# A graph network's second layer: its node stage as a pipeline of two tiles, with the third layer's neighbour weight applied before the gather

### Which function is being tuned?

```python
# second layer, per node (y comes from a scan over the sorted nodes)
h_local = elu((agg + x.reshape(n, NH, FOUT)).reshape(n, NH * FOUT) + gat_b)
h_local = _layer_norm(h_local, ln_local_g, ln_local_b)
h_attn = _layer_norm(x + y[inv], ln_global_g, ln_global_b)
gate = sigmoid(h_local @ wl.T + h_attn @ wg.T)
h = gate * h_local + (1.0 - gate) * h_attn
ff = relu(h @ ff1_w.T + ff1_b) @ ff2_w.T + ff2_b
layer1 = _layer_norm(h + ff, ln2_g, ln2_b)
# third layer
seg_sum = segment_sum(nodes[senders], receivers)
h_neigh = seg_sum / maximum(counts, 1.0)[:, None]
h = concatenate((nodes, h_neigh), axis=1)
layer2 = h @ W_left + b_left + nodes @ W_right
# between the layers
x = _layernorm(x + layer1); x = _layernorm(x + layer2)
```

### What was edited?

`layer1_nodes` works on units of two tiles (25 units, the last of one tile). In iteration i, unit i is at its start, unit i-1 at the gate, i-2 at the feed-forward, i-3 at the second norm and i-4 at the output, and all loops are unrolled. ELU minus its constant is computed as min(exp(a), 1) + relu(a) on a sum that PE forms in PSUM; the four norms take 1/sqrt as exp(-0.5 ln(var + eps)); ScalarE applies three of the norms and, on the transposed rows, the gain and shift of two; the sigmoid is exp(-ln(1 + exp(-x))); the biases and h are added by PE. The output rows are multiplied by the lower half of `W_left` (`low`), and the products are the table of the next edge pass. `layer2_nodes` loses its own product with that weight.

Of `layer1_nodes` the diff shows what is added and what is kept; the lines taken out are in the listing above, and empty lines and some declarations are left out.

```diff
@@ -1625,201 +1625,410 @@
+PAIR_TILES = [(lo, min(2, T - lo)) for lo in range(0, T, 2)]
+NU = len(PAIR_TILES)
+class Norm:
+    def __init__(self, st, name, eps):
+        self.eps = eps
+        self.s6, self.mv = st.sb(f"{name}_s6", [P, 2, 2, 6]), st.sb(f"{name}_mv", [P, 2, 2, 2])
+        self.log, self.rstd, self.less = (st.sb(f"{name}_{x}", [P, 2, 2]) for x in ("log", "rstd", "less"))
+        self.seen, self.logged, self.rooted, self.set = (st.sem(f"{name}_{x}") for x in ("seen", "logged", "rooted", "set"))
+    def stats(self, link, u, rows, n):
+        dve, b = link.eng, u % 2
+        for i in range(n):
+            link.n += 1
+            dve.bn_stats(self.s6[:, b, i, :], rows[:, i, :]).then_inc(link.sem, 1)
+        dve.wait_ge(link.sem, link.n)
+        for i in range(n):
+            dve.bn_aggr(self.mv[:, b, i, :], self.s6[:, b, i, :]).then_inc(self.seen, 1)
+    def root(self, act, u, n, free):
+        b = u % 2
+        act.wait_ge(self.seen, 2 * u + n)
+        if u >= 2:
+            act.wait_ge(free, u - 1)
+        act.activation(self.log[:, b, 0:n], self.mv[:, b, 0:n, 1], ACT.Ln, bias=self.eps[:, 0:1]).then_inc(self.logged, 1)
+        act.wait_ge(self.logged, u + 1)
+        act.activation(self.rstd[:, b, 0:n], self.log[:, b, 0:n], ACT.Exp, scale=-0.5).then_inc(self.rooted, 1)
+    def offset(self, pool, u, n, free):
+        b = u % 2
+        pool.wait_ge(self.rooted, u + 1)
+        if u >= 2:
+            pool.wait_ge(free, u - 1)
+        for i in range(n):
+            last = pool.tensor_scalar(self.less[:, b, i:i + 1], self.mv[:, b, i, 0:1], -1.0, self.rstd[:, b, i:i + 1], ALU.mult, ALU.mult)
+        last.then_inc(self.set, 1)
+    def scale(self, act, u, to, rows, n, done):
+        b = u % 2
+        act.wait_ge(self.set, u + 1)
+        for i in range(n):
+            last = act.activation(to[:, i, :], rows[:, i, :], ACT.Identity, scale=self.rstd[:, b, i:i + 1], bias=self.less[:, b, i:i + 1])
+        last.then_inc(done, 1)
+def layer1_nodes(nc, c, acc, xr, rden, rank_i, y_seq, w, w_next, table):
     with Stage(nc, "node1") as st:
...
         FF = 2 * D
         MF = FF // P
+        RING = 4
         wl, wg = st.sb("wl", [P, KD, D]), st.sb("wg", [P, KD, D])
         f1, f2, f1b = st.sb("f1", [P, KD, FF]), st.sb("f2", [P, MF, D]), st.sb("f1b", [P, MF])
...
+        cols = {n: st.sb(n, [P, KD]) for n in ("ln_local_g", "ln_local_b", "ln_global_g", "ln_global_b")}
+        wide = {n: st.sb(n, [P, D]) for n in ("ln2_g", "ln2_b")}
+        gat_b, ff2_b = st.sb("gat_b", [1, 2, D]), st.sb("ff2_b", [1, D])
+        yg = st.sb("yg", [P, RING, 2, D])
+        sc, e, r, z, hl, hg, s = (st.sb(x, [P, 2, 2, D]) for x in ("sc", "e", "r", "z", "hl", "hg", "s"))
+        lT, gT, gate, hT = (st.sb(x, [P, 2, KD, 2, P]) for x in ("lT", "gT", "gate", "hT"))
+        rT = st.sb("rT", [P, 2, MF, 2, P])
+        p_a, p_l, p_g = st.ps("p_a", [P, 2, D]), st.ps("p_l", [P, KD, 2, P]), st.ps("p_g", [P, KD, 2, P])
+        p_gate = st.ps("p_gate", [P, KD, 2, P])
+        p_f = [st.ps(f"p_f{i}", [P, 2, 2, P]) for i in range(2)]
+        p_s, p_y = (st.ps(x, [P, 2, D]) for x in ("p_s", "p_y"))
+        low, xT = st.sb("low", [P, KD, D]), st.sb("xT", [P, 2, KD, 2, P])
...
+        y_got = [st.sem(f"y_got{i}") for i in range(RING)]
+        eps = st.sb("eps", [P, 1])
+        local, glob, second, last_norm = (Norm(st, x, eps) for x in ("local", "glob", "second", "last"))
+        loads = 6 + len(cols) + len(wide) + 3
+        def units(i, *lags):
+            return [i - lag if 0 <= i - lag < NU else None for lag in lags]
         with nc.Block() as block:
             @block.sync
             def _(sp):
+                col = lambda v: v.rearrange("(k p) -> p k", p=P)
                 for dst, src in ((wl[:, :, :], halves_of(w["wlT"])), (wg[:, :, :], halves_of(w["wgT"])),
...
+                                 (low[:, :, :], w_next), (f1[:, :, :], halves_of(w["ff1_wT"])), (f2[:, :, :], w["ff2_wT"].rearrange("(k p) n -> p k n", p=P))):
                     sp.dma_start(dst, src).then_inc(weights, 16)
...
+                sp.dma_start(f1b[:, :], col(w["ff1_b"]), allow_slow_non_contiguous=True).then_inc(weights, 16)
...
+                for u in range(0, NU, 4):
+                    end = min(u + 4, NU)
+                    at = slice(2 * u, min(2 * end, T))
+                    sp.wait_ge(x_taken, end)
+                    sp.dma_start(tiles_of(table)[:, at, :], acc[:, at, 0:D]).then_inc(kept, 16)
+                sp.wait_ge(kept, 16 * -(-NU // 4))
             @block.gpsimd
             def _(pool):
...
+                def gather(u):
+                    lo, n = PAIR_TILES[u]
+                    if u >= RING:
+                        pool.wait_ge(hg_set, u - RING + 1)
+                    for i in range(n):
+                        pool.indirect_dma_start(out=yg[:, u % RING, i, :], out_offset=None, in_=y_seq,
+                                                in_offset=bass.IndirectOffsetOnAxis(ap=rank_i[:, lo + i:lo + i + 1], axis=0)).then_inc(y_got[u % RING], 16)
+                for u in range(RING - 1):
+                    gather(u)
+                for i in range(NU + 3):
+                    now, one, three, later = units(i, 0, 1, 3, 1 - RING)
+                    if one is not None:
+                        local.offset(pool, one, PAIR_TILES[one][1], hl_set)
+                    if three is not None:
+                        second.offset(pool, three, PAIR_TILES[three][1], s_set)
+                    if now is not None:
+                        glob.offset(pool, now, PAIR_TILES[now][1], hg_set)
+                    if later is not None:
+                        gather(later)
             @block.scalar
             def _(act):
...
+                def parts(u):
+                    lo, n = PAIR_TILES[u]
+                    return u % 2, lo, n
+                def scale_global(u):
+                    b, _, n = parts(u)
+                    if u >= 2:
+                        act.wait_ge(g_turned, u - 1)
+                    glob.scale(act, u, hg[:, b, :, :], yg[:, u % RING, :, :], n, hg_set)
+                def scale_local(u):
+                    b, _, n = parts(u)
+                    if u >= 2:
+                        act.wait_ge(l_turned, u - 1)
+                    local.scale(act, u, hl[:, b, :, :], z[:, b, :, :], n, hl_set)
+                def move(u, turned, moved, to, p, gain, shift):
+                    b, _, n = parts(u)
+                    act.wait_ge(turned, u + 1)
+                    if u >= 2:
+                        act.wait_ge(h_set, u - 1)
+                    for k in range(KD):
+                        last = act.activation(to[:, b, k, 0:n, :], p[:, k, 0:n, :], ACT.Identity, scale=gain[:, k:k + 1], bias=shift[:, k:k + 1])
+                    last.then_inc(moved, 1)
+                def scale_second(u):
+                    b, _, n = parts(u)
+                    if u >= 2:
+                        act.wait_ge(out_set, u - 1)
+                    second.scale(act, u, s[:, b, :, :], p_s, n, s_set)
+                def elu(u):
+                    b, _, n = parts(u)
+                    act.wait_ge(a_made, u + 1)
+                    if u >= 2:
+                        act.wait_ge(local.seen, 2 * u - 2)
+                    act.activation(e[:, b, 0:n, :], p_a[:, 0:n, :], ACT.Exp).then_inc(e_set, 1)
+                    act.activation(r[:, b, 0:n, :], p_a[:, 0:n, :], ACT.Relu).then_inc(e_set, 1)
+                def gates(u):
+                    b, _, n = parts(u)
+                    act.wait_ge(gated, u + 1)
+                    if u >= 2:
+                        act.wait_ge(h_set, u - 1)
+                    x = gate[:, b, :, 0:n, :]
+                    act.activation(x, p_gate[:, :, 0:n, :], ACT.Exp, scale=-1.0).then_inc(gate_part, 1)
+                    act.wait_ge(gate_part, 2 * u + 1)
+                    act.activation(x, x, ACT.Ln, bias=c.ones[:, 0:1]).then_inc(gate_part, 1)
+                    act.wait_ge(gate_part, 2 * u + 2)
+                    act.activation(x, x, ACT.Exp, scale=-1.0).then_inc(gate_set, 1)
+                def feed(u):
+                    b, _, n = parts(u)
+                    if u >= 2:
+                        act.wait_ge(s_made, u - 1)
+                    for m in range(MF):
+                        act.wait_ge(f_made, u * 2 + m // 2 + 1)
+                        act.activation(rT[:, b, m, 0:n, :], p_f[m // 2][:, m % 2, 0:n, :], ACT.Relu, bias=f1b[:, m:m + 1]).then_inc(f_set, 1)
+                def move_out(u):
+                    b, _, n = parts(u)
+                    act.wait_ge(x_turned, u + 1)
+                    if u >= 2:
+                        act.wait_ge(x_made, u - 1)
+                    act.activation(xT[:, b, :, 0:n, :], p_g[:, :, 0:n, :], ACT.Copy).then_inc(x_moved, 1)
+                def take_out(u):
+                    _, lo, n = parts(u)
+                    act.wait_ge(x_made, u + 1)
```

(284 more changed lines are left out.)

117 lines of the change are left out of this document (removed).

### What did one profiled run look like?

The page is one execution under the profiler, slowest core; times in us unless marked ns, Lnnn a source line. Parts: engine busy times, 40 slices in busy tenths (PEclk is TensorE's granted clock), DMA queues, the critical chain, the costliest instruction groups (busy, mean ns, idle before and its releaser), DMA issues. The chain is left out here.

```text
span 8777.8 us, 111367 instructions
## 1 busy us (share of the span) xinstructions
PE 5217.7 (59%) x16913; PEld 3418.7 (39%) x16914; DVE 5857.5 (67%) x11845; ACT 3431.2 (39%) x10745; POOL 5893.3 (67%) x5946
## 2 busy tenths in 40 slices
PE   0033155656576776577775656666667777677775
PEld 0021044445232333344443444444445444445443
DVE  9989644445699999766666864444446666655556
ACT  0001033333444444588883210000048888533333
POOL 4777777776788888577772117777427777377775
PEclk9999977777777777777777878778877777777777
DMA  1021133333100000344551003333225555354444
GB/s 31 1 20 39 50 105 105 105 105 111 41 10 10 14 10 8 92 133 132 132 132 51 25 29 105 105 105 105 75 80 133 133 133 133 93 134 131 130 130 118
DMA packets 383968, 731.14 MB, mean 83 GB/s; under 512 B 137089, under 2 KB 205074, under 8 KB 383186
## 3 DMA queue, kind: packets, MB, share of 16 engines
q0 software_dynamic: 254432, 564.71, 24.1%
q1 hardware_dynamic: 129394, 164.96, 6.7%
HBM read 672.47 MB, written 56.81 MB: 83 GB/s over the span
## 5 line engine op out<-in xcount | busy, mean ns | idle before, releaser
L730 POOL DMA_INDIRECT pass_g<-tab,pass_stage x3328 | 3167.6, 952 | 1190.8 <-issue 1009.7
L751 PE MATMUL pass_agg<-pass_msg,pass_oh 128*128 128x260 f32 (+2 forms) x6656 | 2519.5, 545 | 725.9 <-ACT pass_msg L692 521.6
L813 DVE TENSOR_TENSOR acc<-acc,pass_agg 128x260 f32 (+2 forms) x4160 | 1762.8, 424 | 1528.5 <-PE pass_agg L751 1090.4
L751 PEld LDWEIGHTS pass_agg<-pass_msg,pass_oh 128*128 128x128 f32 x6656 | 1711.0, 273 | 1409.4 <-ACT pass_msg L692 483.7
L692 ACT ACTIVATE pass_msg<-pass_g,pass_msg 128x64 f32<-128x64 f32 (+1 forms) x7488 | 1954.0, 351 | 10.1
L161 POOL DMA_INDIRECT by_dst<-mamba_spay,mamba_sidx x782 | 1022.3, 1307 | 255.4 <-issue 228.0
L730 POOL DMA_INDIRECT pass_g<-table,pass_stage x832 | 786.6, 945 | 269.2 <-issue 253.1
L199 POOL DMA_INDIRECT by_src<-place_spay,place_sidx x782 | 750.5, 960 | 309.8 <-issue 237.8
L751 PE MATMUL pass_agg<-pass_g,pass_oh 128*128 128x258 f32 x1664 | 562.2, 510 | 402.0 <-DMA pass_g<-tab,pass_stage 381.8
L739 PE MATMUL pass_ed<-pass_edb,pass_ohT 128*128 x2520 | 340.8, 185 | 772.7 <-issue 679.0
L1274 PE MATMUL mamba_pY<-mamba_hC,ident 128*128 128x448 f32 x896 | 535.2, 733 | 352.4 <-DVE mamba_hC L1564 352.3
(11 more groups left out here) (322 smaller groups left out, 6283.5 us busy)
## 6 DMA issues: line engine op xcount, KB each, us to landing
pass_row<-local_rows SPq DMA_DIRECT2D x318, 256.0 KB, 3.6
pass_g<-tab,pass_stage POOLq DMA_INDIRECT x3328
pass_g<-table,pass_stage POOLq DMA_INDIRECT x832
tab<-acc SPq DMA_DIRECT2D x14, 910.0 KB, 4.3
by_src<-place_spay,place_sidx POOLq DMA_INDIRECT x782
by_dst<-mamba_spay,mamba_sidx POOLq DMA_INDIRECT x782
tab<-acc SPq DMA_DIRECT2D x7, 899.5 KB
place_x_in<-in_x_dram SPq DMA_DIRECT2D x7, 896.0 KB, 5.2
```

Of the source, the lines that this page charges most:

```text
L730: pool.indirect_dma_start(out=g[:, k, j, 0:gw], out_offset=None, in_=table, in_offset=bass.IndirectOffsetOnAxis(ap=stage[:, k, j:j + 1], a ...
L751: pe.matmul(p_agg[j % 4][:, 0:mw], oh[:, k, j, :], msg[:, k % MD, j, 0:mw], start=True, stop=True).then_inc(agg, 1)
L813: dve.tensor_tensor(acc[:, tid, 0:mw], acc[:, tid, 0:mw], p_agg[j % 4][:, 0:mw], ALU.add).then_inc(added, 1)
```

### How long did it take before?

| | before |
|---|---|
| median time of 3 runs | 8774.0 us (8772.69 to 8775.37) |
| profiled execution, time and span | 8779.48 us, span 8777.8 us |
| PE busy | 5217.7 us (59%) |
| DVE busy | 5857.5 us (67%) |
| ACT busy | 3431.2 us (39%) |
| POOL busy | 5893.3 us (67%) |
| mean granted TensorE clock | 0.784 of full speed |

### What was predicted before the run?

The busiest engine, ACT, was to set the second layer's node stage's pace. 8774 us plus 150 for that stage minus 105 for the third layer's stage gave about 8820 us, range 8740 to 8890.

### What happened to the run time?

Slower: a run takes 1.4% more time than it did.

The changed kernel takes 8897.01 us (median of 4 runs, 8893.28 to 8900.97) against 8773.35 us: the ratio is 1.0141, 95% interval 1.0123 to 1.0158. It is slower by 124 us, where 46 us were forecast and 8890 us was the upper bound.

What follows compares the result with a forecast made beforehand.

Steps and rivals of the forecast that it cites:

- The third layer's stage: Third layer's stage, 198.0 us before: without the neighbour product it resembles an 88 us stage, so 105 us come off.
- The table loads: Second layer's node stage, on ACT: a load at each change between Ln and Exp, ten a unit, 12.8 us.
- the term for waits: Second layer's node stage: 50 us of PE waits inside units, 16 for weights, 40 for filling and draining.
- errors in the waits: Second layer's node stage: the forecast's caveat that errors in its estimated waits could turn the small sum; no size given.
- 10 us of matmuls at the high clock and 19 at the low one: PE's matmul work per unit in the second layer's node stage: 10 us at the high clock, 19 at the low.
- the sum for ACT: Second layer's node stage: ACT needs about 25 us a unit, 24.5 units 612 us; with waits near 720 us.
- The named way to the other side: Second layer's node stage: one set serves Ln and Exp, 320 us of loads vanish, near 8540 us; chance one in ten.
- A reading that was off: Second layer's node stage before the change: DVE, busy 412.05 us, waits for the gate and the feed-forward products.

### Why the prediction failed in size

The direction was right, for a part of the right reason; the rise was 124 us where 46 were forecast. The change lengthened the second layer's node stage by 227.4 us (568.96 to 796.38) and shortened the third layer's by 111.4 (201.27 to 89.84). The forecast had 150 and 105.

- **The third layer's stage.** It was forecast to lose 105 us, by likeness with a stage that had no neighbour product; it lost 111.4. Right.
- **The table loads.** A load of ScalarE's function table (ACT is ScalarE) was expected at every change between Ln and Exp: ten a unit of two tiles, counted from a Ln in another stage. 250 loads of 1283 ns came, 320.8 us, and ACT was busy 622.17 us where 612 were forecast. Right. With one load of 1283 ns placed by hand the same 125 Lns and 175 Exps ran without another.
- **The step that failed is the term for waits.** The stage was to be ACT's work plus 50 us of waits for PE (TensorE), 16 for the weights and 40 for filling and draining, 106 in all; beside ACT's work it measured 174 us (796.38 less 622.17). ACT's waits for two products of PE alone, the sums before ELU and the gate product, came to 146.6 us, of which 21.3 are the first wait of the stage. With 10 us more of ACT work that made the stage 76 us longer than the forecast 720. The forecast had itself named errors in the waits as a risk. Two things about PE were wrong beneath that term. Its work was put at "10 us of matmuls at the high clock and 19 at the low one" for a unit. The stage before has rows at both levels: four records of 256 columns took 1.03 us where the granted clock was 1.00 (from 4725 to 4734 us) and 1.91 to 2.07 where it was 0.50 (from 4719.8 to 4723). The 10 and 19 come out if each record of the trace is taken for one matmul, but a float32 matmul of 256 columns has two records of about 0.22 us at the high level. An estimate from a stretch at the full granted clock, in the run with PE's gaps filled, gives 19 us at the high level (26.0 us for a unit, less 6.9 of unread matmuls and waits), and in the changed kernel PE was busy 592.34 us in the stage, 24 a unit, beside ACT's 25. And the clock that PE's gaps leave it had no price.
- **The main cause** of the slower kernel is that the stage is now a ring of two nearly full engines. ACT has 622.17 us of work, half of it table loads, which is more than the whole stage took before; PE has 592.34; and they hand each unit back and forth (turned rows, sums before ELU, gate products) in a fixed order, so that each waits for the other. With one table set, and thus without 249 loads, the stage lost only 87 us; with the additions of x, h and the biases on PE left out of the computation it lost 70; with both, 226, back to 570.21 us, the length before the change, and the kernel then took 8671.49 us, 0.9878 of before. The two edits together are worth more than their sum, since each alone leaves the other engine to wait for.
- **The clock is in the ring, and it is worth more than the whole miss.** PE waits 4.1 and 2.4 us a unit for ACT (101.5 us over 25 units, 56.9 over 24), and most of the first matmuls behind these gaps, for which ACT then waits, ran at the low level (granted clock 0.50 from 4994 to 4997 us): four records in 1.9 to 2.05 us instead of 1.03. With matmuls that nobody reads in the gaps, and all loads kept, the granted clock of the stage went from 0.80 to 0.94 (from 4800 to 5300 us, from 0.82 to 1.00), ACT's two waits for PE shrank by 91.4 us and the kernel lost 90. The stage then took 705.92 us, less than the forecast 720: the sum for ACT was sound, and what it lacked was the low level of the clock behind PE's gaps.
- **The named way to the other side**, 320 us saved and 8540 us if one set served Ln and Exp, was wrong as a price: that case was run and took 8812.88 us, still slower than before, because PE's work stood behind the loads.
- **A reading that was off, without weight in the sum:** in the stage before, VectorE was said to wait for the gate and the feed-forward products. Such waits came to 14.2 and 33.9 us, once each; ACT's square roots (43.0 us, 28 times) and exponentials (29.1 us, 7 times) cost it more.
- **Open:** how the parts add up to 227 us is not settled, for they overlap; one set together with filled gaps was not tried, so it is not known whether the kernel can be made faster than the one before with nothing left out. That a load costs nothing where ACT waits for PE rests on the waits (50 loads, 64 us, took 70.6 us out of them, and the stage grew by 3), not on the totals. Leaving out the projection took 52 us from PE and 22 from ACT and shortened the stage by only 7: ACT's wait for the sums grew by 20 us and the granted clock fell from 0.80 to 0.77, but which of these caused the other is not shown.

### What carries over to other kernels?

When work moves to engines that were idle, sum all of them for one unit, not only the fullest. Here ACT came to 25 us and PE to 24, they handed over to each other several times a unit, the period was 29 to 30 us, and taking work from one of them gave back only a part. Before a price per matmul is used, divide the records of a group by the matmuls in the code. Gaps on TensorE can have a second price, the clock behind them. Here the granted clock was 0.50 behind a gap of 2.0 us (from 4994 to 4997 us), on the very matmuls that the other engine waited for, and with the gaps filled it was 1.00 from 4800 to 5300 us and the kernel took 90 us less; filling the gaps is a cheap test.

### What did the runs show of the hardware?

- One load of 1.28 us placed by hand (set number 6) served all 125 Lns and 175 Exps of the stage. In the changed kernel as written the stage has 250 loads of 1.28 us, one at every change between Ln and Exp, with about 0.02 us of idle time on either side.
- Of two hand-placed loads of the same set in a row only one is in the trace: 100 were placed in the units and 50 came, one for each pair.
- Matmuls that nobody reads, 598 records in the gaps of the stage, made the kernel 90 us faster: the gate's 16 records of a unit took 3.7 us in the units of the timeline instead of 5.1 to 6.7, and the granted clock from 4800 to 5300 us was 1.00 instead of 0.82.
- One float32 matmul of 256 columns is two records of the trace (16 for the gate's eight in a unit), 0.43 us together at a granted clock of 1.00; a float32 transpose of 128 columns is one (98 records for the 98 turns of the local rows), four in 0.60 to 0.66 us at that clock.
